# A two-layer transformer kernel: who loads the first weights, VectorE's order in a slot, and where the first attention loads begin

### What does this kernel compute?

```python
xn = _layernorm(x)
x = x + _L0_attn_ref(xn, qkvw, qkvb, ow, ob) \
      + _L0_ffn_ref(xn, W_base, b_base, W_router, b_router, lora_A, lora_B)
xn = _layernorm(x)
x = x + _L1_attn_ref(xn, Wq, bq, Wk, bk, Wv, bv, Wo, bo) \
      + _L1_ffn_ref(xn, qweight, lut4, lut8, bias)

def dequant_kbit(qweight, lut, bit):           # layer 1's feed-forward weights
    for p in range(bit):                       # plane p holds bit p of each code
        bits = (qweight[p][:, :, None] >> shifts & 1).reshape(O, I32 * 32)
        idx = idx | bits << p
    return jnp.take_along_axis(lut, idx, axis=1)
```

### What was edited?

SyncE issues the loads of layer 0's Q, K, V, base and expert weights, without a wait for x, and ScalarE keeps the small ones. In VectorE's program `slot(ot)`, which holds the masks and one-hots of a slot, stands right behind the Q/K evacuation, ahead of `code_plane`, `statistics` and `normalise`. The 13 loads of the first attention step, which SyncE issued in one stretch between the second and the third chunk, are issued one behind each store of the third chunk. This holds for both layers; the first two parts act in layer 0 alone.

```diff
--- before.py
+++ after.py
@@ -463,9 +463,15 @@
             sp.dma_start(xb[0], x[0:CHUNK, :].rearrange("(t p) d -> p t d", p=P)).then_inc(s_x0, DMA)
             sp.dma_start(cst[:, :], consts).then_inc(s_cst, DMA)
             sp.dma_start(shf[:, :], shifts.partition_broadcast(P)).then_inc(s_cst, DMA)
-            sp.wait_ge(s_x0, DMA)
-            sp.dma_start(qwt[:, :, :, :], qweight.rearrange("(k p) e w -> p k e w", p=P)).then_inc(D["qw"], DMA)
-            sp.wait_ge(D["qw"], START + DMA)
+            w = lambda a: a.rearrange("(k p) n -> p k n", p=P)
+            for s, dst, src in (
+                    (s_wqk, wqkv[:, :, 0:2 * DIM], w(qkvw)[:, :, 0:2 * DIM]),
+                    (D["qw"], qwt[:, :, :, :], qweight.rearrange("(k p) e w -> p k e w", p=P)),
+                    (s_wv, wqkv[:, :, 2 * DIM:], w(qkvw)[:, :, 2 * DIM:]),
+                    (s_wv, bv[:, 0], bv0.partition_broadcast(P)),
+                    (s_wv, bv[:, 1], bv1.partition_broadcast(P)),
+                    (s_wy, wff[:, :, :], w(wbase)), (s_wy, lb[:, :], lora_b)):
+                sp.dma_start(dst, src).then_inc(s, DMA)
             def code_store(ot):
                 sp.wait_ge(D["code"], START + 2 * (ot + 1))
                 for j in range(4):
@@ -479,6 +485,8 @@
                     parts = (qp if ot < KT else kp)[l]
                     dst = parts[:, bass.ds(b * DIM + ot % KT * P, P), bass.ds(c * CHUNK, CHUNK)]
                     sp.dma_start(dst.rearrange("c p t -> p c t"), qs[:, ot % 2]).then_inc(S[f"qk_out{ot % 2}"], DMA)
+                    if i == NCH:
+                        part_load(l, 0, 0, ot)
                 if l == 0 and i + 1 < KT:
                     code_store(i + 1 if i else 0)
                 for t in range(TT):
@@ -487,6 +495,8 @@
                     sp.dma_start(dst.rearrange("s p w -> p s w"),
                                  vt[:, t % 2].rearrange("p (s h) w -> p s (h w)", s=QUADS))\
                       .then_inc(S[f"v_out{t % 2}"], DMA)
+                    if i == NCH:
+                        part_load(l, 0, 0, QKT + t)
                 if last:
 
                     sp.wait_ge(s_ones, ONES[l][1])
@@ -496,6 +506,8 @@
                     sp.wait_ge(S["y_used"], START + TT * i + t + 1)
                     sp.dma_start(resd[l][bass.ds(i * CHUNK + t * P, P), :], rt[:, t % 2])\
                       .then_inc(S[f"y_out{t % 2}"], DMA)
+                    if i == NCH and t == 0:
+                        value_load(l, 0, 0)
                 if l == 0 and i == 0:
                     code_store(1)
 
@@ -507,15 +519,19 @@
                 for q in ("v_out0", "v_out1", "y_out0", "y_out1"):
                     sp.wait_ge(S[q], START + DMA * n * TT // 2)
 
+            def part_load(l, it, st, m):
+
+                n, side = divmod(m, SIDES)
+                key, n = divmod(n, len(Q_ROWS))
+                parts, stage, rows = ((qp[l], qst, Q_ROWS), (kp[l], kst, K_ROWS))[key]
+                src = parts[rows[n], bass.ds(it * QUAD * HD, QUAD * HD), :]
+                r = ROWS * side + n * HD
+                sp.dma_start(stage[l][st][r:r + HD].bitcast(F32),
+                             src.rearrange("(j e d) t -> e d j t", e=SIDES, d=HD)[side]).then_inc(A[l][f"load{st}"], DMA)
+
             def load(l, it, st):
-                s = A[l][f"load{st}"]
-                for parts, stage, rows in ((qp[l], qst, Q_ROWS), (kp[l], kst, K_ROWS)):
-                    for n, part in enumerate(rows):
-                        src = parts[part, bass.ds(it * QUAD * HD, QUAD * HD), :]
-                        for side in range(SIDES):
-                            r = ROWS * side + n * HD
-                            sp.dma_start(stage[l][st][r:r + HD].bitcast(F32),
-                                         src.rearrange("(j e d) t -> e d j t", e=SIDES, d=HD)[side]).then_inc(s, DMA)
+                for m in range(LOADS):
+                    part_load(l, it, st, m)
 
             def value_load(l, it, st):
                 src = vp[l][bass.ds(it, 1)].rearrange("o (k p) w -> p (o k) w", p=P)
@@ -529,8 +545,6 @@
                 stored(l, NCH)
                 if l:
                     sp.wait_ge(A[0]["pv_done"], START + len(GROUPS[0]) * STEPS)
-                load(l, 0, 0)
-                value_load(l, 0, 0)
                 for c in range(NCH):
                     chunk_stores(l, NCH + c, 1, c, c == NCH - 1)
 
@@ -757,17 +771,10 @@
             copy = lambda o, i: act.activation(o, i, ACT.Copy)
             w = lambda a: a.rearrange("(k p) n -> p k n", p=P)
             ER = EXPERTS * RANK
-            for n, (s, dst, src) in enumerate((
-                    (s_wrl, wrl[:, :, 0:ER], w(lora_a)), (s_wrl, wrl[:, :, ER:], w(wrout)),
+            for s, dst, src in ((
+                    s_wrl, wrl[:, :, 0:ER], w(lora_a)), (s_wrl, wrl[:, :, ER:], w(wrout)),
                     (s_wrl, brt[:, :], brout.partition_broadcast(P)),
-                    (s_wqk, bqk[:, 0], bqk0), (s_wqk, bqk[:, 1], bqk1),
-                    (s_wqk, wqkv[:, :, 0:2 * DIM], w(qkvw)[:, :, 0:2 * DIM]),
-                    (s_wv, wqkv[:, :, 2 * DIM:], w(qkvw)[:, :, 2 * DIM:]),
-                    (s_wv, bv[:, 0], bv0.partition_broadcast(P)),
-                    (s_wv, bv[:, 1], bv1.partition_broadcast(P)),
-                    (s_wy, wff[:, :, :], w(wbase)), (s_wy, lb[:, :], lora_b))):
-                if n == 5:
-                    act.wait_ge(s_x0, DMA)
+                    (s_wqk, bqk[:, 0], bqk0), (s_wqk, bqk[:, 1], bqk1)):
                 act.dma_start(dst, src).then_inc(s, DMA)
             for s in counted[::2]:
                 act.sem_inc(s, START)
@@ -1098,6 +1105,7 @@
                         dve.wait_ge(S["qk_f"], START + n + 1)
                         dve.scalar_tensor_tensor(out=qsr[:, a, 1], in0=banks[4 + a], scalar=bqk[:, l, ot:ot + 1],
                                                  in1=qs[:, a, 0], op0=ALU.add, op1=ALU.subtract).then_inc(S["qk_lo"], 1)
+                        slot(ot)
                         if l == 0 and i + 1 < KT:
                             code_plane(i + 1 if i else 0, ot, then)
                         if more:
@@ -1111,7 +1119,6 @@
                             dve.wait_ge(S["nsqrt"], START + i + 1)
                             dve.tensor_scalar(nrm[:, 2], nrm[:, 1], NORM_T, None, ALU.is_gt).then_inc(S["mask"], 1)
                             dve.tensor_scalar(nrm[:, 3], nrm[:, 1], NORM_T, None, ALU.is_le).then_inc(S["mask"], 1)
-                        slot(ot)
                     for t in range(TT):
                         n = TT * i + t
```

### What does the profiler show before the change?

One profiled execution on the slowest core, in us unless ns is written; L12 is line 12 of the kernel. 1 busy time (PEld: TensorE's weight loads), 2 busy tenths in 40 slices (PEclk: granted clock), 3 DMA queues, 4 the chain that ended last, 5 costly groups with the idle time before them and its releaser, 6 DMA issues.

```text
span 2118.7 us, 27540 instructions
## 1 busy us (share of the span) xinstructions
PE 1996.6 (94%) x10480; PEld 835.2 (39%) x10480; DVE 1323.1 (62%) x1709; ACT 990.3 (47%) x2041; POOL 442.4 (21%) x720
## 2 busy tenths in 40 slices
PE   5999899999999999999999999989999999999995
PEld 3443434333333333333333444434344444444432
DVE  3764454668999999999981222222447788867611
ACT  1110110107887888788877211101027777767730
POOL 2111111011121112121212201100013444434530
PEclk9989899998999999999999899999979999989998
DMA  5646763463333443344320525341444556556324
GB/s 202 166 126 168 148 165 92 127 142 54 67 50 48 68 69 50 48 89 87 69 68 7 152 89 159 86 132 54 110 76 66 85 87 93 94 100 120 75 67 161
DMA packets 152051, 207.56 MB, mean 98 GB/s; under 512 B 25712, under 2 KB 96368, under 8 KB 149872
## 3 DMA queue, kind: packets, MB, share of 16 engines
q1 hardware_dynamic: 118720, 140.18, 31.1%
q0 software_dynamic: 29696, 60.35, 11.7%
q10 hardware_dynamic: 3504, 5.27, 0.7%
HBM read 131.25 MB, written 73.40 MB: 97 GB/s over the span
## 4 chain that ended last, share of the span: by engine, by line
PE 84%; DVE 6%; DMA 4%; ACT 2%; issue 2%; POOL 0%; SPq 0%; DVEq 0%; ACTq 0%; POOLq 0%
PE pair L1250 24%; PE bank L1574 18%; PE pair L1513 17%; PE bank L1556 10%; PE bank L1250 9%; DVE mx L1167 3%; DMA q_parts<-arena 2%; PE pair L1256 2%; PE pair L1396 1%; DMA res<-arena 1%; PE bank L1265 1%; ACT arena L874 1%; DMA dni<-den 0%; PE pair L1357 0%; DMA arena<-rden 0%
## 5 line engine op out<-in xcount | busy, mean ns | idle before, releaser
L1167 DVE TENSOR_REDUCE mx<-pair 128x2 f32<-128x1024 f32 (+3 forms) x840 | 899.3, 1107 | 153.3 <-PE pair L1513 77.3
L874 ACT ACTIVATE arena<-bank 128x512 f32<-128x512 f32 (+3 forms) x1167 | 580.4, 564 | 215.8 <-PE bank L1556 211.3
L874 ACT ACTIVATE prx<-bank 128x512 f32<-128x512 f32 (+2 forms) x582 | 285.9, 548 | 95.7 <-PE bank L1556 95.1
L1250 PE MATMUL pair<-arena,wqkv 128*128 128x512 f32 x512 | 249.4, 628 | 9.7 <-DVE arena L1099 7.6
L1556 PE MATMUL bank<-qst_first,kst_first 50*128 50x512 f32 (+3 forms) x629 | 243.0, 460 | 3.6 <-ACT prx L874 3.5
L666 POOL DMA_DIRECT2D ctx<-cx x256 | 124.9, 493 | 579.7 <-ACT cx L757 577.9
L1574 PE MATMUL bank<-arena 128*32 128x512 f32 (+3 forms) x1632 | 210.0, 588 | 2.1 <-POOL arena L659 1.6
L1556 PE MATMUL bank<-qst_third,kst_third 50*128 50x512 f32 (+3 forms) x560 | 208.2, 443 | 2.8 <-ACT arena L874 2.1
L1556 PE MATMUL bank<-qst_second,kst_second 50*128 50x512 f32 (+3 forms) x560 | 210.8, 446 | 0.1
L832 ACT ACTIVATE arena<-pair,bqk 128x512 fp32r<-128x512 f32 x64 | 44.0, 687 | 356.3 <-PE pair L1250 309.0
L1513 PE MATMUL pair<-kst_second,qst_second 48*128 48x512 f32 (+3 forms) x560 | 189.9, 450 | 5.5 <-DVE mx L1167 5.2
(11 more groups left out here) (154 smaller groups left out, 2138.9 us busy)
## 6 DMA issues: line engine op xcount, KB each, us to landing
q_parts<-arena SPq DMA_DIRECT2D x32, 512.0 KB, 3.4
k_parts<-arena SPq DMA_DIRECT2D x32, 512.0 KB, 2.8
v_ones<-arena SPq DMA_DIRECT2D x32, 512.0 KB, 3.2
arena<-v_ones SPq DMA_DIRECT2D x22, 512.0 KB, 10.6
qst_first<-q_parts SPq DMA_DIRECT2D x72, 128.0 KB, 4.4
kst_first<-k_parts SPq DMA_DIRECT2D x72, 128.0 KB, 7.4
wo<-code_halves POOLq DMA_DIRECT2D x8, 1024.0 KB, 6.5
prx<-code_halves POOLq DMA_DIRECT2D x8, 1024.0 KB, 5.9
```

Source lines behind the costliest of these rows:

```text
L874: act.activation(o, banks[ring_use(l, score_place(l, 4 * n + k))[0]][:, off:], ACT.Exp, scale=SCALE)\
L1167: dve.reduce_max(mx[:, it % 2, half, 2 * side:2 * side + 2, qt:qt + 1], pair[n % 2][:, :, 0:w], AX)\
L1250: last = pe.matmul(o, a, b, start=start and n == 0, stop=stop and n == len(pairs) - 1)
```

### How fast was the old version?

| quantity | before |
|---|---|
| median of 3 runs | 2113.5 us (2107.72 to 2113.83) |
| profiled execution: time, span | 2120.68 us, 2118.7 us |
| busy: TensorE, VectorE, ScalarE, GpSimd | 94%, 62%, 47%, 21% |
| first matmul begins | 25.25 us |
| granted TensorE clock, mean | 0.959 |
| DMA, 0 to 20 us | busy share 0.91, 318 GB/s |
| load of Q and K weights (2048 KB): issue begins, landing after | 7.23 us, 11.5 us |

### What was expected?

TensorE, busy 94% of the span, was taken as the bound, so gains come where it stands still: 8.5 + 9 + 4 = 21.5 us, 20 us kept, 2113.5 - 20 = 2093.5 us, range 2083 to 2106.

### What happened to the run time?

Run time went down by 1.4%.

| | before | with the change |
|---|---|---|
| median | 2112.61 us (2107.72 to 2113.83, 4 runs) | 2083.3 us (2077.0 to 2086.76, 4 runs) |
| ratio to before | | 0.9862, 95% interval 0.9832 to 0.9892 |
| profiled span | 2118.7 us | 2084.8 us |
| granted TensorE clock, mean | 0.959 | 0.963 |
| first matmul begins | 25.25 us | 15.54 us |

The kernel is 29.3 us faster between the medians, 1.4%. Measured again later, beside seven fresh runs of the kernel before, it took 2082.35 us against 2115.77 us, ratio 0.9831 (0.9795 to 0.9866). The profiled execution of the kernel before took 2120.68 us, 7 us above the highest of the runs in the table, so the profiled spans differ by 33.9 us and not by 29.3 us.

What follows compares the result with a forecast made beforehand.

Steps and rivals of the forecast that it cites:

- The term for the loads: Third chunk's stores, both layers: begun one by one, the 13 loads give back most of TensorE's waits, 9 us in all.
- The term for VectorE's order: TensorE's waits for a one-hot (3.76 us) and a mask (2.15 us): masks ahead of unpacking gain 4 us.
- The term for the opening: Kernel start: with six of eleven loads moved to SyncE, ScalarE waits only until about 12 us; 8.5 us gained.
- The 1.5 us kept back for gaps that move elsewhere: Gaps closed in the front may be partly replaced by other waits, so 20 us of 21.5 us is kept.
- The way to the other side: Late tables: 16 one-hots each holding TensorE 3 us cost 48 us, about 2140 us; chance of over 0.3% slower 0.03.

### Why was the prediction right, and where its steps were not?

The prediction was 2093.5 us with a range of 2083 to 2106 us, from three gains: 8.5 us in the opening, 9 us from the loads, 4 us from VectorE's order, less 1.5 us. The direction was right, and the measured 2083.3 us lies just inside the range, 10 us below the forecast. That it lies inside is in part luck: measured again, the change took 2082.35 us, just below the range. What was too small is the gain of the loads and of the order: forecast at 13 us together, they gained 25.0 us in a kernel that has both without the weights' move (2090.8 us against 2115.77 us).

**The main cause of the outcome is the loads of the next stage, begun one behind each store instead of 13 in one stretch.** With that alone the kernel went from 2116.03 to 2094.2 us, 21.8 us, ratio 0.9893 (0.9858 to 0.9929). Before, the first Q stores behind the 13 loads landed late (in layer 0 14.0 us median against 3.3 us with the loads spread out, in layer 1 12.4 us against 5.4 us), ScalarE could not overwrite one of the two Q/K buffers, VectorE stood behind ScalarE, and TensorE behind VectorE: 8.20 us in layer 0's third chunk and 8.14 us in layer 1's. For the 8.20 us the trace names no releaser; the one-hot that TensorE then looks up with ended at 255.15 us, 0.1 us before TensorE went on. With the loads spread out both waits are gone. Whether the queue's order or the shared DMA engines made the store late stays open.

**The term for the loads was mis-sized, 9 us for 20.6 us in the two third chunks.** Two things failed in it. First, the place in layer 1: the prediction took a wait of 3.76 us at 1308.54 us for the one behind the loads. That row lies in the second chunk, which runs from 1266.7 to 1359.2 us; such a wait is still there, 1.7 to 2.8 us long, in the five profiles with the loads spread out. The loads are begun at 1362.56 us, in the third chunk, and the wait there is the 8.14 us at 1384.81 us. A row has to be put into its stage by the issue that it hangs on, not by its likeness. Second, a stall costs more than its length: after the 8.14 us TensorE did 16 matmuls in 9.78 us where the 16 before took 7.03 us. With the loads spread out all 32 took 13.90 us, against 24.78 us. By the Trainium skill ("TensorE: Matmul & The Clock Gate", Part 1), "the default state is throttled, and activity releases the throttle"; behind this stall the rows agree: the granted clock was 1.00 up to 1379 us, 0.50 (1.2 GHz, the lower of its two levels) from 1381 to 1389 us, and 1.00 (2.4 GHz) again from 1391 us on.

**The term for VectorE's order was mis-sized, 4 us for 13.8 us** (2102.21 us with the order alone against 2116.03 us, ratio 0.9938, 0.9917 to 0.996, so 8.5 to 17.6 us). The prediction counted single waits of TensorE, 3.76 us for a one-hot and 2.15 us for a mask. The traces show some 12 us: 5.0 us of idle time went in the second chunk of layer 0 and 5.0 us in the third, and about 2 us came from the clock: around the second chunk's wait of 3.76 us it dipped to 0.91 over 20 us in all three profiles without the order, and in none of the five with it. The second chunk won another 4.5 us or so in the profile with the order alone, through a clock of 0.91 instead of 0.66 in its first 18 us. That is not the order's: in other kernels with the same order this stretch had 0.65, 0.67, 0.72 and 1.00. Some of the order's gain is not there a second time: beside the loads it shortens the third chunk of layer 0 by 0.5 us instead of 4.6 us.

**The term for the opening, 8.5 us, was right for the first matmul, which came 9.7 us earlier, and only partly for what follows.** Its mechanism held: ScalarE, rid of six loads, was ready at 7.17 us and then waited for the shifts until 12.32 us. Wrong was that the weights "have time: needed near 28 us": ScalarE waits for the Q/K weights and biases before it copies the first transposed tile. The biases took 15.0 us to land instead of 9.3 us, beside the weights that SyncE now began at 2.32 us without waiting for x, and TensorE stood still for 1.70 us. Holding the weights back until x had landed did not help, since then the Q/K weights landed last (17.7 us). And the first matmuls are slow wherever they stand: eight transposes took 1.94 us in the opening and 1.04 us at 93.70 us. The product with the router and expert weights behind them, 7.31 us before, took 8.8 to 10.7 us in the four profiles where it came early. That this is the price of coming early is not shown, for it took 9.24 us once where it did not come early, in the kernel with VectorE's order alone. In the whole change, 9.7 us at the first matmul were 7.6 us at the start of that product and 1.6 us at the second chunk in one profile, 6.1 us at the second chunk in another. To the end it brought 3.7 us alone, which is within the noise, and 8.4 us beside the other parts, where all four runs with it were faster than all four without.

**The 1.5 us kept back for gaps that move elsewhere** had the right sign and was probably too small. The three parts measured alone multiply to 0.9813, and the whole was 0.9862 (0.9832 to 0.9892) and 0.9831 (0.9795 to 0.9866), 4 to 10 us less gain than the parts would give. The intervals of the three parts are together about as wide as that, so the size stays open. The one overlap that the traces show is that of order and loads in layer 0's third chunk, about 4 us.

**The way to the other side** did not occur. A one-hot ahead of unpacking waited for its table up to 5.8 us (9.2 us over two waits, against 3.7 us before), and TensorE's longest wait in a look-up was 3.02 us, where it had been 8.20 us.

### What carries over to other kernels?

Where one queue carries both the stores that free a small ring of buffers and a bulk of loads that nobody needs yet, begin the loads one behind each store; price the bulk by the landing of the first store behind it and follow who waits for that, in every stage where the pattern recurs. Put in an in-order engine's program what another engine waits for ahead of what only has to be done some time in the stage. When a wait of TensorE is priced, add the slower matmuls behind it; and where two changes relieve the same stretch, expect one gain there and not two. Before a better clock is put down to a change, look at the same stage in the other profiles, with the change and without it.

### What did the runs show of the hardware?

- A store's landing time depends on what its queue was given before it: 3.3 us in layer 0 and 5.4 us in layer 1 (medians) with one 128 KB load behind each store; 17.1 and 14.1 us for the first store behind 12 loads of 128 KB and one of 512 KB. The Trainium skill ("DMA: Bandwidth & Descriptors", Queues, rings and completion order) says that SyncE has one ring on each of 16 DMA engines, and that each engine takes a ring's descriptors in ring order. The rows agree: the store landed 1.3 to 1.4 us behind the last of the 13 loads in both layers, also where it was begun 10 us after it. They do not exclude that sharing the DMA engines did part of it.
- Loads of 4 KB on ScalarE's queue took 15.0 us to land while SyncE's queue carried 2 MB and more, 11.0 us when SyncE began that bulk only once x had landed, and 9.3 us in the kernel before.
- Issuing can take long: SyncE's issue of two loads of 256 KB took 6.74 us in the opening, where the DMA engines were busy with a share of 0.98, and its issue of the first Q store behind the 13 loads took 7.32 us in layer 0, against 0.4 to 0.6 us for most others.
- The granted clock is recorded as 1.00 for TensorE in the first stretch of the execution, although its first eight transposes ran at about half the rate of later ones (1.94 against 1.04 us). In one profile the product with the router and expert weights at 22.05 us took 9.28 us with 1.00 beside it, against 7.31 us elsewhere. In the opening, the lengths of the matmuls are the better sign of the clock.
- The second chunk of layer 0 was 109.9 us long in one profile of the kernel after and 103.7 us in another. TensorE's idle time was 1.0 us in both; what differed was the clock of the first 18 us, 0.65 and 1.00. TensorE had waited 3.72 us ahead of it in the first and 2.31 us in the second. Effects of a few us, read from one profile each, are within that.
- The clock can fall without a wait: before, in the second chunk of layer 0, it was 1.00 from 107 to 109 us and 0.50 from 111 to 117 us, while TensorE was busy all the time from 103 us on.
